# A feed-forward block between two chunks: ScalarE modulates and rounds, VectorE makes the low half in two steps, and three pieces of work change places

## The chip, the cores and the metric

One core of one Trainium2 chip runs the whole kernel. The metric is the device time of one execution in microseconds. Three runs of the kernel before took 1843.95, 1845.81 and 1848.05 us, so the median is 1845.81 us. The profiled execution took 1845.5 us.

The engines are named as the profile names them: PE is TensorE (matrix products; PEld is its loading of weights), DVE is VectorE, ACT is ScalarE, POOL is GpSimd, and SP issues the DMAs.

## The reference, cut to what matters

A transformer layer is computed whose norms are modulated by a condition vector. x is 4 x 1024 x 512 in fp32.

```python
mod = (silu(c) @ wmod).reshape(4, 6, 1, 512)      # sa, ca, ga, sb, cb, gb
h = layernorm(x) * (1 + ca) + sa
x = x + ga * attention(h)                          # 16 heads, scores * mask, then softmax
h = layernorm(x) * (1 + cb) + sb
gate, up = split(h @ w_gu.T)                       # w_gu: 2816 x 512, 4-bit values, one scale per 128 inputs
y = (silu(gate) * up) @ w_down.T                   # w_down: 512 x 1408
x = x + gb * (y / sqrt(mean(y * y) + 1e-6))
```

(ga and gb are first moved away from zero.) The change lies in the last five lines, the feed-forward block.

## The kernel before, in words

The attention part ends at about 1070 us. The feed-forward block then works on 8 chunks of 512 tokens. Every fp32 product is built from rounded operands: a number is split into a high half (rounded to fp32r) and a low half (what the rounding left), and two or three matmuls are added in PSUM.

One chunk runs through 11 windows, j = 0 to 10, one for each 128 rows of gate and up. A window has eight units `("gu", j, w, g)`: w is 0 for gate and 1 for up, g is the group of 128 inputs with a scale of its own. PE makes a unit with two matmuls (L1727: high half, low half of h). Each unit fills one of four PSUM banks in turn, and each is emptied, with its scale, by one instruction: units with g = 0 and 1 by ACT (L1805), those with g = 2 and 3 by DVE (L1920). POOL adds the two sums (`join`, L1662), ACT applies silu (L1820), POOL multiplies gate and up (`multiply`, L1669), ACT rounds the product to its high half (`high`, L1815) and POOL makes the low half (`low`, L1655). Two windows later PE multiplies by w_down (`down`, L1736) into four banks `ps_y`, one for each 128 tokens.

The order within a window is written out by hand for each engine, and each engine works through its list strictly in order. PE's is: units (0,0) and (0,2), down for tokens 0; (0,1) and (0,3), down for tokens 1; (1,0) and (1,2), down for tokens 2; (1,1) and (1,3), down for tokens 3 (numbers in brackets are w and g). A unit waits until the bank four units back is empty.

Between two chunks lies what this document calls **the turn**. PE transposes the normalised tokens of the next chunk into the four banks (L1717), in the order k = 0, 2, 1, 3 (`TURNS`). Each transposed bank has to be modulated (times 1 + cb, plus sb, both one number for each partition), rounded and split into `h_part[0]` and `h_part[1]`:

- DVE modulates the bank in place (`hidden_full`, L1902);
- ACT copies the bank into `h_part[0]`, which rounds it (`hidden_high`, L1785). In ACT's list two of these stand ahead of `high` of window 10, and two behind it;
- DVE subtracts, bank minus `h_part[0]`, into `h_part[1]` (`hidden_low`, L1908); this also frees the bank and lets PE start the unit that uses this k.

DVE's list in the turn is full(0), full(2), low(0), full(1), low(2), full(3), low(1), low(3). Meanwhile PE has 12 matmuls of `down` for window 9.

In the first windows of the next chunk the old chunk is finished. In window 0 PE makes the last `down` (window 10). ACT squares and sums `ps_y` for tokens 0 and 1 (L1825); DVE does the same for tokens 2 and 3 with bn_stats, bn_aggr and a tiny scalar_tensor_tensor (`mean_square`: L1928, L1931, L1934), at the end of its window 0. POOL turns the four sums into 1/rms (`root`: L1643, L1646, L1649), in its window 0 ahead of `multiply`. DVE scales `ps_y` by it (`scaled`, L1943) and adds it to x (`output`, L1949), tokens 0 and 1 at the end of its window 1, tokens 2 and 3 in window 2. PE's `down` of window 2, which starts a new sum in `ps_y`, waits for `scaled`.

There are seven such turns; the first chunk's own turn is written elsewhere (L1378 to L1383) and is not touched.

## Time and profile before

| | us |
|---|---|
| median of three runs (lowest, highest) | 1845.81 (1843.95, 1848.05) |
| the profiled execution | 1845.5 |
| its span, first to last instruction | 1843.7 |
| PE busy in the span | 1726.9 (94%) |
| DVE busy | 1207.4 (65%) |
| ACT busy | 864.7 (47%) |
| POOL busy | 841.3 (46%) |

The span is the time between the first and the last instruction on record; 1.8 us of the execution lie outside it. A busy time is the sum of an engine's instructions. PE's granted clock is given as a share of full speed: 1.00 is 2.4 GHz, 0.50 is 1.2 GHz. In a list of waits or in a timeline, "[0.82 <-POOL act_part L1655]" behind an instruction means that its engine stood idle for 0.82 us just before it, and that POOL's instruction on line 1655, which writes act_part, ended the wait.

### The profile page before, as it was taken

What the parts mean: (1) busy time and instruction counts of PE and PEld (TensorE: products, weight loads), DVE (VectorE), ACT (ScalarE), POOL (GpSimd) and SP (SyncE); (2) the same over time, 40 slices, a digit from 0 to 9 for tenths busy, and PEclk for the clock granted to TensorE, in tenths of its full rate; (3) what the DMA queues carried; (4) which work ended last, traced back from release to release, by engine and by line L of the source; (5) the groups of instructions that cost most, each with busy time, mean ns of one, the idle gap of its engine ahead of it and who ended that gap; (6) DMA issues with size and microseconds to landing.
All of it is one profiled execution on the core that took longest, in us unless ns stands there. A gap on an engine that the chain in (4) does not pass through costs nothing. (4 is left out here: it accounts for less than half of the span.)

```text
span 1843.7 us, 30577 instructions
## 1 busy us (share of the span) xinstructions
PE 1726.9 (94%) x9562; PEld 1199.3 (65%) x9562; DVE 1207.4 (65%) x2664; ACT 864.7 (47%) x1646; POOL 841.3 (46%) x836
## 2 busy tenths in 40 slices
PE   7999999979999999999999869999999999999986
PEld 6787787745555555555555437777777777777765
DVE  6736678567777777777777444656666666666664
ACT  2322232245555555555555434545454545454553
POOL 3100000044444544444454335666666666665675
PEclk9989999979999999999999989999999999999998
DMA  7557655555555555455453343020202020202000
GB/s 278 194 173 235 219 196 176 197 110 137 126 141 120 132 137 137 113 128 125 112 122 86 97 99 96 12 86 13 87 12 86 12 83 16 80 18 74 1 23 23
DMA packets 156317, 198.83 MB, mean 108 GB/s; under 512 B 14195, under 2 KB 80755, under 8 KB 155647
## 3 DMA queue, kind: packets, MB, share of 16 engines
q1 hardware_dynamic: 155646, 196.48, 37.5%
q8 instruction: 65, 1.06, 0.2%
q14 instruction: 94, 0.76, 0.1%
q10 hardware_dynamic: 512, 0.53, 0.1%
HBM read 117.78 MB, written 78.66 MB: 107 GB/s over the span
## 5 line engine op out<-in xcount | busy, mean ns | idle before, releaser
L1305 ACT ACTIVATE probsT<-ps_st 128x512 f32<-128x512 f32 (+3 forms) x768 | 336.6, 492 | 279.5 <-PE ps_st L1168 235.0
L1727 PE MATMUL bank<-h_part,guT 128*128 128x512 f32 x1408 | 396.8, 405 | 42.4 <-ACT acc L1805 13.3
L1920 DVE SCALAR_TENSOR_TENSOR acc<-bank,gsc,acc 128x512 f32<-128x512 f32 x352 | 263.8, 750 | 210.1 <-ACT acc L1805 134.1
L1727 PEld LDWEIGHTS bank<-h_part,guT 128*128 128x128 f32 x1408 | 268.7, 193 | 118.0 <-DVE acc L1920 22.9
L1736 PE MATMUL ps_y<-dnT,act_part 128*128 128x512 f32 x1056 | 305.8, 403 | 13.4 <-POOL act_part L1655 8.3
L187 DVE CUSTOM_DVE_ANT_0 ps_r<-ps_r,lower 128x128 f32<-128x128 f32 (+1 forms) x480 | 224.8, 512 | 114.6 <-PE ps_r L174 110.9
L1662 POOL TENSOR_TENSOR acc<-acc,second 128x512 f32<-128x512 f32 x176 | 231.6, 1322 | 145.4 <-DVE acc L1920 144.2
L1168 PE MATMUL ps_st<-qstack,kstack 98*128 98x512 f32 (+2 forms) x768 | 285.3, 389 | 6.2 <-DMA qstack<-cT 5.0
L1736 PEld LDWEIGHTS ps_y<-dnT,act_part 128*128 128x128 f32 x1056 | 201.3, 193 | 66.3 <-POOL act_part L1655 11.7
L174 PE MATMUL ps_r<-kstack,qstack 96*128 96x512 f32 (+1 forms) x720 | 239.9, 365 | 0.0
L1168 PEld LDWEIGHTS ps_st<-qstack,kstack 98*128 98x128 f32 x768 | 143.8, 190 | 144.2 <-issue 70.2
L609 PE MATMUL ps_proj<-h_part,w_part 128*128 128x512 f32 x768 | 192.1, 403 | 0.1
L190 DVE TENSOR_REDUCE mx<-ps_r 128x1 f32<-128x512 f32 x240 | 155.3, 682 | 44.1 <-PE ps_r L174 42.6
L1805 ACT ACTIVATE second<-bank,gsc 128x512 f32<-128x512 f32 x176 | 121.0, 688 | 119.3 <-PE bank L1727 118.1
L1805 ACT ACTIVATE acc<-bank,gsc 128x512 f32<-128x512 f32 x176 | 119.7, 680 | 110.0 <-PE bank L1727 106.2
L1085 POOL TENSOR_SCALAR_AFFINE_SELECT probsT<-probsT 128x512 f32<-128x512 f32 x128 | 81.2, 635 | 191.9 <-ACT probsT L1305 191.9
L609 PEld LDWEIGHTS ps_proj<-h_part,w_part 128*128 128x128 f32 x768 | 144.2, 191 | 35.5 <-DVE h_part L714 1.2
L1190 PE MATMUL ps_o<-probsT,v_sb 128*32 128x512 f32 (+3 forms) x1536 | 163.6, 497 | 2.5 <-ACT probsT L1305 0.3
L1188 PE MATMUL ps_sum<-probsT,ones 128*32 128x512 f32 (+3 forms) x1536 | 159.8, 486 | 0.0
L1655 POOL TENSOR_TENSOR act_part<-acc,act_part 128x512 fp32r<-128x512 f32 x88 | 113.4, 1288 | 91.1 <-ACT act_part L1815 79.7
L174 PEld LDWEIGHTS ps_r<-kstack,qstack 96*128 96x128 f32 x720 | 135.2, 191 | 24.6 <-DVE mx L190 8.7
L1669 POOL TENSOR_TENSOR acc<-acc 128x512 f32<-128x512 f32 x88 | 115.3, 1310 | 14.2 <-POOL acc L1662 13.2
(156 smaller groups left out, 2047.2 us busy)
## 6 DMA issues: line engine op xcount, KB each, us to landing
qstack<-q_hi SPq DMA_DIRECT2D x64, 256.0 KB, 4.4
kstack<-k_hi SPq DMA_DIRECT2D x64, 256.0 KB, 5.7
xh<-in_L_attn_x_dram SPq DMA_DIRECT2D x32, 256.0 KB, 4.5
q_hi<-qk_out SPq DMA_DIRECT2D x32, 256.0 KB, 2.2
q_lo<-qk_out SPq DMA_DIRECT2D x32, 256.0 KB, 2.6
k_hi<-qk_out SPq DMA_DIRECT2D x32, 256.0 KB, 2.1
k_lo<-qk_out SPq DMA_DIRECT2D x32, 256.0 KB, 2.4
v_rows<-v_out SPq DMA_DIRECT2D x32, 256.0 KB, 2.0
```

The lines of the kernel that those rows point to most:

```text
L174: ins = pe.matmul(bank[:, a * width:(a + 1) * width], qstack[m % 2][0:STACK_K, h, i * P:(i + 1) * P], kstack[m % 2][0:STACK_K, h, first:fi ...
L187: ins = dve.tensor_tensor_reduce(row, row, lower[:, HALF - valid:HALF], 1.0, 0.0 if i < QT - 1 else LOWEST, ALU.mult, ALU.max, accum_out=to)
L609: ins = pe.matmul(bank[:], w[:, c * P:(c + 1) * P], h, start=(z == 0), stop=(z == 3 * KC - 1))
L1168: pe.matmul(ps_st[u % RING][:, at:HALF], kstack[n % 2][0:ROWS, h, j * P:(j + 1) * P], qstack[n % 2][0:ROWS, h, half * HALF + at:(half + 1) ...
L1188: ins = pe.matmul(ps_sum[rows, cols:HALF], ones[:], probsT[blk % RING][:, h, cols:HALF], start=(j == 0), stop=last)
L1190: ins = pe.matmul(ps_o[rows, cols:HALF], v_sb[n % 2][:, j, rows], probsT[blk % RING][:, h, cols:HALF], start=(j == 0), stop=last)
L1305: act.activation(probsT[blk % RING][:, h, at:HALF], ps_st[u % RING][:, at:HALF], ACT.Exp).then_inc(exp_done, 1)
L1662: pool.tensor_tensor(acc[j % 3][:, w, :], acc[j % 3][:, w, :], second[j % 2][:, w, :], ALU.add).then_inc(summed, 1)
L1727: ins = pe.matmul(span.bank(unit)[:], guT[:, g, o:o + P], h_part[y][:, g, :], start=(y == 0), stop=(y == 1))
L1736: ins = pe.matmul(ps_y[a][:], act_part[x][:, j % 3, a * P:(a + 1) * P], dnT[y][:, j, :], start=(j == 0 and z == 0), stop=(j == IC - 1 and ...
L1805: act.activation(to[:, w, :], span.bank(unit)[:], ACT.Copy, scale=gsc[:, o:o + 1]).then_inc(act_freed, 1)
L1920: dve.scalar_tensor_tensor(out=a, in0=span.bank(unit)[:], scalar=gsc[:, o:o + 1], in1=a, op0=ALU.mult, op1=ALU.add).then_inc(dve_freed, 1)
```

## The change

`hidden_full` is gone. ACT now modulates and rounds in one instruction, from the transposed bank straight into `h_part[0]`: Identity with scale and bias, each a pointer to one number for each partition. DVE makes the low half in two steps: `hidden_rest` computes bank times scale minus `h_part[0]` into a new SBUF buffer `h_rest` (and frees the bank), `hidden_low` adds the bias into `h_part[1]`. PE's first units wait for `hidden_low` by a semaphore of its own. ACT's waits in `hidden_high` are now on PE.

In POOL's window 0, `multiply` comes ahead of `root`. On DVE, `mean_square` is cut into three: the two bn_stats and then the two bn_aggr stay at the end of window 0, and the two tiny instructions move into window 1, behind the first bank that DVE empties there.

```diff
                     join(span, n, j, 0)
                     join(span, n, j, 1)
+                    multiply(n, j)
                     if j == 0 and ending is not None:
                         root(ending)
-                    multiply(n, j)
...
                     if j == 0 and w == 0 and ("tr", g) in span.kind.at:
-                        pe.wait_ge(dve_freed, span.dve_freed(("tr", g)))
+                        pe.wait_ge(h_low, KC * (n - 1) + TURNS.index(g) + 1)
...
-                def hidden_high(n, k):
-                    act.wait_ge(h_full, KC * n + TURNS.index(k) + 1)
+                def hidden_high(span, n, nb, k):
+                    act.wait_ge(filled, span.full(("tr", k)))
+                    if k == TURNS[0]:
+                        act.wait_ge(filled, span.full(("gu", IC - 1, 1, 3)))
                     fence(act)
-                    act.activation(h_part[0][:, k, :], ps_of_turn(k)[:], ACT.Copy).then_inc(h_hi, 1)
+                    act.activation(h_part[0][:, k, :], ps_of_turn(k)[:], ACT.Identity, scale=modT[:, CB, k, bass.ds(nb, 1)], bias=modT[:, SB, k, bass.ds(nb, 1)]).then_inc(h_hi, 1)
...
-                def hidden_full(span, n, nb, k):
-                    dve.wait_ge(filled, span.full(("tr", k)))
+                def hidden_rest(n, nb, k):
+                    z = TURNS.index(k)
+                    dve.wait_ge(h_hi, KC * n + z + 1)
+                    if z >= 2:
+                        dve.wait_ge(h_low, KC * (n - 1) + z - 1)
                     fence(dve)
-                    dve.tensor_scalar(ps_of_turn(k)[:], ps_of_turn(k)[:], modT[:, CB, k, bass.ds(nb, 1)], modT[:, SB, k, bass.ds(nb, 1)],
-                                      ALU.mult, ALU.add).then_inc(h_full, 1)
+                    dve.scalar_tensor_tensor(out=h_rest[z % 2][:], in0=ps_of_turn(k)[:], scalar=modT[:, CB, k, bass.ds(nb, 1)], in1=h_part[0][:, k, :].bitcast(F32),
+                                             op0=ALU.mult, op1=ALU.subtract).then_inc(dve_freed, 1)
-                def hidden_low(n, k):
-                    dve.wait_ge(h_hi, KC * n + TURNS.index(k) + 1)
+                def hidden_low(span, n, nb, k):
+                    dve.wait_ge(dve_freed, span.dve_freed(("tr", k)))
                     fence(dve)
-                    dve.tensor_tensor(h_part[1][:, k, :], ps_of_turn(k)[:], h_part[0][:, k, :].bitcast(F32), ALU.subtract).then_inc(dve_freed, 1)
+                    dve.tensor_scalar(h_part[1][:, k, :], h_rest[TURNS.index(k) % 2][:], modT[:, SB, k, bass.ds(nb, 1)], None, ALU.add).then_inc(h_low, 1)
...
                     evict(span, n, j, 0, 2)
+                    if ending is not None and j == 1:
+                        for a in range(2, NT):
+                            mean_square(ending[0], a)
...
                     if ending is not None and j == 0:
-                        mean_square(ending[0], 2)
-                        mean_square(ending[0], 3)
+                        for a in range(2, NT):
+                            output_statistics(ending[0], a)
+                        for a in range(2, NT):
+                            output_aggregate(ending[0], a)
```

DVE in the turn of the steady loop, before. `bank` is the transposed bank, `h_part_3877` the high half, `h_part_3878` the low half, `modT` the modulation.

```order
L1902 ISA
L1902 TENSOR_SCALAR bank<-bank,modT 128x512
L1900 REGISTER_ALU
L1902 ISA
L1902 TENSOR_SCALAR bank<-bank,modT 128x512
L1908 TENSOR_TENSOR h_part_3878<-bank,h_part_3877 128x512
L1900 REGISTER_ALU
L1902 ISA
L1902 TENSOR_SCALAR bank<-bank,modT 128x512
L1908 TENSOR_TENSOR h_part_3878<-bank,h_part_3877 128x512
```

The same place on DVE now:

```order
L1911 ISA
L1911 SCALAR_TENSOR_TENSOR h_rest<-bank,modT,h_part_3877 128x512
L1911 ISA
L1911 SCALAR_TENSOR_TENSOR h_rest<-bank,modT,h_part_3877 128x512
L1915 REGISTER_ALU
L1917 ISA
L1917 TENSOR_SCALAR h_part_3878<-h_rest,modT 128x512
L1909 ISA
L1911 ISA
L1911 SCALAR_TENSOR_TENSOR h_rest<-bank,modT,h_part_3877 128x512
L1915 REGISTER_ALU
L1917 ISA
```

The places in the list are the same, but the first instruction for each k, which needed only PE's bank before, now reads ACT's `h_part_3877`, and the second reads the SBUF buffer `h_rest` and a pointer instead of the PSUM bank.

POOL in window 0 of the next chunk, before. `acc` holds the sums, `ss` the four sums of squares, `rrms` the result of `root`.

```order
L1662 TENSOR_TENSOR acc<-acc,second 128x512
L1641 ISA
L1643 TENSOR_SCALAR ms<-ss 128x2
L1646 TENSOR_SCALAR ms<-ss 128x2
L1649 TENSOR_TENSOR rrms<-ms,half_neg 128x4
L1666 ISA
L1667 ISA
L1669 TENSOR_TENSOR acc<-acc 128x512
```

The same place on POOL now, up to `low` of window 0:

```order
L1668 ISA
L1669 ISA
L1671 TENSOR_TENSOR acc<-acc 128x512
L1643 ISA
L1645 TENSOR_SCALAR ms<-ss 128x2
L1648 TENSOR_SCALAR ms<-ss 128x2
L1651 TENSOR_TENSOR rrms<-ms,half_neg 128x4
L1657 TENSOR_TENSOR act_part<-acc,act_part 128x512
```

The product (now L1671) moved ahead of the three instructions of `root`, which stand between it and `low`.

DVE from the end of window 0 on, before. `yst` and `ymv` are the statistics of `ps_y`.

```order
L1928 BN_STATS yst<-ps_y 128x6
L1929 ISA
L1931 BN_AGGR ymv<-yst 128x2
L1934 SCALAR_TENSOR_TENSOR ss<-ymv 128x1
L1926 REGISTER_ALU
L1928 BN_STATS yst<-ps_y 128x6
L1929 REGISTER_ALU
L1931 BN_AGGR ymv<-yst 128x2
L1934 SCALAR_TENSOR_TENSOR ss<-ymv 128x1
L1912 REGISTER_ALU
L1914 REGISTER_ALU
L1920 SCALAR_TENSOR_TENSOR acc<-bank,gsc,acc 128x512
```

The same place on DVE now:

```order
L1936 BN_STATS yst<-ps_y 128x6
L1934 REGISTER_ALU
L1936 BN_STATS yst<-ps_y 128x6
L1939 ISA
L1941 BN_AGGR ymv<-yst 128x2
L1939 REGISTER_ALU
L1941 BN_AGGR ymv<-yst 128x2
L1921 REGISTER_ALU
L1923 REGISTER_ALU
L1929 SCALAR_TENSOR_TENSOR acc<-bank,gsc,acc 128x512
L1947 SCALAR_TENSOR_TENSOR ss<-ymv 128x1 x2
```

The first bank of window 1 (now L1929) is emptied ahead of the two tiny instructions, and the statistics no longer alternate with what depends on them.

## Rows read from the trace of the kernel before

**Rows 1.** Groups by line on PE, 1100 to 1800 us: count, busy, mean ns, idle before.

```profile
L1727 PE MATMUL bank<-h_part,guT 128*128 128x512 f32 x1335 | 375.0, 403 | 31.3 <-ACT acc L1805 13.3 <-DVE acc L1920 13.2 <-DMA dnT<-dnT_lo 4.6
L1736 PE MATMUL ps_y<-dnT,act_part 128*128 128x512 f32 x991 | 287.1, 402 | 10.7 <-POOL act_part L1655 5.6 <-DVE o_tmp L1943 5.1
```

**Rows 2.** Timeline of PE around the second turn: start, length, instruction, idle before.

```profile
1278.47 1.21 PE L1727 MATMUL bank<-h_part,guT 128*128 128x512 f32 x4
1280.50 0.96 PE L1736 MATMUL ps_y<-dnT,act_part 128*128 128x512 f32 x3 [0.82 <-POOL act_part L1655]
...
1290.29 1.66 PE L1727 MATMUL bank<-h_part,guT 128*128 128x512 f32 x6 [1.67 <-DVE acc L1920]
1293.69 0.73 PE L1727 MATMUL bank<-h_part,guT 128*128 128x512 f32 x2 [1.74 <-ACT acc L1805]
...
1296.15 1.65 PE L1736 MATMUL ps_y<-dnT,act_part 128*128 128x512 f32 x3 [0.82 <-DVE o_tmp L1943]
...
1303.28 1.09 PE L1727 MATMUL bank<-h_part,guT 128*128 128x512 f32 x4
```

**Rows 3.** Windows: busy time of the engines, then PE's granted clock and the DMA's.

```profile
1296.00:1299.40 3.40, 3.25 (x8) 2.58 (x9) 3.40 (x5) 1.70 (x4) 2.50 (x2) 0.50 0.14 55
1388.20:1395.00 6.80, 6.02 (x15) 4.56 (x15) 6.71 (x9) 2.61 (x5) 4.83 (x5) 0.50 0.21 78
...
1755.00:1770.00 15.00, 9.90 (x38) 6.33 (x37) 11.71 (x18) 6.33 (x11) 10.54 (x10) 1.00 0.09 35
```

**Rows 4.** Timeline of PE, first transposes of the turns 1, 2, 3 and 7.

```profile
1179.67 0.65 PE L1717 MATMUL bank<-ident,xhat 128*128 128x128 f32 x4
...
1273.40 0.65 PE L1717 MATMUL bank<-ident,xhat 128*128 128x128 f32 x4
...
1366.45 0.64 PE L1717 MATMUL bank<-ident,xhat 128*128 128x128 f32 x4
...
1740.46 0.62 PE L1717 MATMUL bank<-ident,xhat 128*128 128x128 f32 x4
```

**Rows 5.** Timeline of PE behind the seventh turn.

```profile
1766.78 0.73 PE L1727 MATMUL bank<-h_part,guT 128*128 128x512 f32 x2 [0.76 <-DVE acc L1920]
...
1769.84 1.09 PE L1727 MATMUL bank<-h_part,guT 128*128 128x512 f32 x4
```

**Rows 6.** Timeline of DVE, ACT and POOL in the second turn.

```profile
1275.05 1.53 DVE L1902 TENSOR_SCALAR bank<-bank,modT 128x512 f32<-128x512 f32 x2
...
1276.10 1.20 ACT L1785 ACTIVATE h_part<-bank 128x512 fp32r<-128x512 f32 x2
...
1276.87 1.30 POOL L1669 TENSOR_TENSOR acc<-acc 128x512 f32<-128x512 f32 x1 [0.18 <-POOL acc L1662]
...
1278.36 0.63 ACT L1815 ACTIVATE act_part<-acc 128x512 fp32r<-128x512 f32 x1 [1.06 <-POOL acc L1669]
```

**Rows 7.** One line each: least, median and greatest duration in ns.

```profile
L1805 ACT ACTIVATE second<-bank,gsc x176: 676/688/693, 1094.9 to 1820.6; 128x512 f32<-128x512 f32 x176
...
L1897 DVE TENSOR_SCALAR xhat<-x,mv,rstd x28: 529/856/1628, 1165.8 to 1735.8; 128x512 f32<-128x512 f32 x28
...
L1949 DVE TENSOR_TENSOR x<-x,o_tmp x32: 676/805/1785, 1202.9 to 1840.5; 128x512 f32<-128x512 f32 x32
```

**Rows 8.** Timeline of DVE, ACT and POOL in windows 0 and 1 behind the second turn.

```profile
1286.78 1.30 POOL L1662 TENSOR_TENSOR acc<-acc,second 128x512 f32<-128x512 f32 x1 [1.94 <-DVE acc L1920]
...
1287.68 0.41 DVE L1934 SCALAR_TENSOR_TENSOR ss<-ymv 128x1 f32<-128x1 f32 x1
...
1289.48 0.75 DVE L1920 SCALAR_TENSOR_TENSOR acc<-bank,gsc,acc 128x512 f32<-128x512 f32 x1
...
1289.96 1.02 POOL L1649 TENSOR_TENSOR rrms<-ms,half_neg 128x4 f32<-128x4 f32 x1 [0.18 <-POOL ms L1646]
...
1292.43 0.63 ACT L1815 ACTIVATE act_part<-acc 128x512 fp32r<-128x512 f32 x1 [3.92 <-POOL acc L1669]
...
1295.35 1.40 DVE L1943 SCALAR_TENSOR_TENSOR o_tmp<-ps_y,rrms,gate_of 128x512 f32<-128x512 f32 x2
```

More of the change, by code:

```diff
@@ L1450, in adaln_block @@
             yg = sb("yg", [P, D], F32)
+            h_rest = [sb(f"h_rest{i}", [P, TOK], F32) for i in range(2)]
             acc = [sb(f"acc{i}", [P, 2, TOK], F32) for i in range(3)]
@@ L1469, in adaln_block @@
             dve_freed = sem("dve_freed")
+            h_low = sem("h2_low")
             summed = sem("summed")
@@ L1849, in steady @@
                     for k in TURNS[:2]:
-                        hidden_high(t + 1, k)
+                        hidden_high(span, t + 1, nb, k)
                     high(t, IC - 1, True)
                     for k in TURNS[2:]:
-                        hidden_high(t + 1, k)
+                        hidden_high(span, t + 1, nb, k)
                     for j in range(EARLY_J):
@@ L1920, in evict, with output_statistics, output_aggregate @@
                     dve.scalar_tensor_tensor(out=a, in0=span.bank(unit)[:], scalar=gsc[:, o:o + 1], in1=a, op0=ALU.mult, op1=ALU.add).then_inc(dve_freed, 1)
+                def output_statistics(t, a):
+                    dve.wait_ge(down_done, NT * (IC * t + IC - 1) + a + 1)
+                    fence(dve)
+                    dve.bn_stats(yst[:, a - 2, :], ps_y[a][:]).then_inc(yst_self, 1)
+                def output_aggregate(t, a):
+                    dve.wait_ge(yst_self, 2 * t + a - 1)
+                    fence(dve)
+                    dve.bn_aggr(ymv[:, a - 2, :], yst[:, a - 2, :]).then_inc(ymv_self, 1)
                 def mean_square(t, a):
                     z = a - 2
-                    dve.wait_ge(down_done, NT * (IC * t + IC - 1) + a + 1)
-                    fence(dve)
-                    dve.bn_stats(yst[:, z, :], ps_y[a][:]).then_inc(yst_self, 1)
-                    dve.wait_ge(yst_self, 2 * t + z + 1)
-                    fence(dve)
-                    dve.bn_aggr(ymv[:, z, :], yst[:, z, :]).then_inc(ymv_self, 1)
                     dve.wait_ge(ymv_self, 2 * t + z + 1)
@@ L1989, in hidden @@
                 def hidden(span, n, nb):
-                    hidden_full(span, n, nb, TURNS[0])
+                    hidden_rest(n, nb, TURNS[0])
                     for p in range(1, KC):
-                        hidden_full(span, n, nb, TURNS[p])
-                        hidden_low(n, TURNS[p - 1])
-                    hidden_low(n, TURNS[-1])
+                        hidden_rest(n, nb, TURNS[p])
+                        hidden_low(span, n, nb, TURNS[p - 1])
+                    hidden_low(span, n, nb, TURNS[-1])
                 def opening():
@@ L2011, in closing @@
                         window(Span(CLOSING, t), t, j)
+                    for a in range(2, NT):
+                        output_statistics(t, a)
+                    for a in range(2, NT):
+                        output_aggregate(t, a)
                     for a in range(2, NT):
```

## The prediction

> **What bounds the kernel now.** I read the busy shares first, then the groups by line on PE, then the timeline of one turn. PE is busy for 94% of the span, so only the places where it stands idle, or runs at half clock, can give time back. The groups by line show where it is idle in the feed-forward block: 31.3 us ahead of the gate and up matmuls (4.6 of them a DMA at the start) and 10.7 us ahead of the down matmuls [rows 1]. That is 37.4 us, about 5.3 us for each of seven turns, and the timeline shows that nearly all of it falls within 18 us of a turn. In the second turn, which I take as the pattern (the others repeat it), PE waits five times [rows 2]: 0.82 us for POOL's low half of window 10; 1.67 us for a bank that DVE empties late, because it stands behind the statistics; 1.74 us for a bank that ACT empties late, because ACT's list waits for POOL's product, which stands behind `root`; 0.16 us (not among the rows); and 0.82 us for DVE's `scaled`.
>
> Then comes a second price. From 1296.0 us on the granted clock is 0.50, which is 1.2 GHz, for 3.4 us [rows 3]; what PE did before the fall was stand idle for 4.4 of the 7.5 us from 1288.6 on. Six of the seven turns have such a fall; three of them last 6.8 us (one of them is shown), three 3.4 us, and behind the seventh turn the clock is 1.00 throughout [rows 3].
>
> A falling clock costs less than it seems, since DVE is late there anyway. The seventh turn shows it: with full clock, PE stands 0.76 us before unit (1,2) of window 2, waiting for DVE [rows 5]. From the first transpose to the start of window 3 it takes 1769.84 - 1740.46 = 29.38 us; the second turn, with its 3.4 us at half clock, takes 1303.28 - 1273.40 = 29.88 us [rows 2, 4, 5]. The long falls cost more: the six periods between the transposes of turns 1 and 7 have a mean of (1740.46 - 1179.67) / 6 = 93.47 us, the one behind the second turn has 1366.45 - 1273.40 = 93.05 us [rows 4], so a mean turn is 0.42 us longer than the pattern.
>
> **First part: the modulation.** Removed are four `hidden_full` for each turn (two took 1.53 us [rows 6]). They stood beside PE's 12 down matmuls, and PE was not held by them: it went on at 1278.47 straight behind those matmuls [rows 2]. So removing them gains PE nothing. What is added is a dependence: DVE's first step for each k now waits for ACT.
>
> ACT's Identity does not occur in this trace in this form. Below it stands the copy it replaces, two in 1.20 us, 0.60 each [rows 6]; ACT's eviction with one pointer takes 0.69 [rows 7]. One pointer thus costs 0.1 us; with two I take 0.78, between 0.60 and 0.90. DVE's first step is like the eviction of a bank, 0.75 [rows 8]. Its second step is a tensor_scalar from SBUF to SBUF, as L1897 is: 0.53 us at least and 1.63 at most [rows 7]; I take 0.53, because POOL is idle where it falls, and keep 1.63 as the upper end.
>
> Now the turn, in the pattern's times. ACT starts k = 0 at 1276.10 as before [rows 6] and is done at 1276.88, k = 2 at 1277.6. DVE's steps for them run from 1277.0 to 1278.45, then the low half of k = 0 to 1278.9 (POOL's product ends at 1278.17, so the way is free). PE starts at 1278.97 instead of 1278.47. The next place decides. The low half of k = 2 is behind the first step of k = 1 in DVE's list, and that one now waits for ACT. ACT does k = 1 only behind `high`, which waits for POOL's product and starts at 1278.36 [rows 6]. So: `high` to 1278.99, ACT's k = 1 to 1279.68, plus 0.14 for the signal (such a step takes 0.06 from DVE to PE and 0.19 from POOL to ACT [rows 2, 6, 8]), DVE's first step to 1280.57, low half of k = 2 to 1281.02, PE's second unit at 1281.08. Two matmuls later the `down` of window 10 starts, at 1281.64 instead of 1280.50 [rows 2]; the 0.82 us for POOL are swallowed by the new wait. The low halves of k = 1 and 3 follow at 1282.4 and 1282.8 and hold PE for another 0.1. PE is **1.2 us late** behind the turn, and everything that follows with it. With the copy's 0.60 it would be 0.9; with a low half of 1.63 us, 2.3.
>
> At this place a rule of the Trainium skill speaks against the change. The rows show for the same kind of DVE instruction 0.53 us at the least and 1.63 us at the most [rows 7]. The page "SBUF — State Buffer", section "Who interferes with whom", says that a tensor_scalar in a two-port mode and a GpSimd instruction exclude each other for a whole instruction, the first to start going first, while a DVE instruction with one SBUF input and no such mode is left alone. By it the old low half (one operand in PSUM) could not meet POOL and the new one can: if it did, the turn would cost the 2.3 us.
>
> **Second part: POOL's product ahead of root, and the split statistics.** All times here are still the pattern's; the 1.2 us are added at the end. POOL's last sum of window 0 ends at 1286.78 + 1.30 = 1288.08 [rows 8]. The product now starts 0.18 later, takes 1.30 [rows 6], and ACT's `high` follows 0.19 later, at 1289.75 instead of 1292.43 [rows 8]: **2.68 us earlier**. ACT's next eviction frees the bank for which PE waited until 1293.69, and with DVE's two evictions behind it the `scaled` of token tile 0, at 1295.35 [rows 8]. This whole chain moves by 2.68, if nothing else is late:
>
> - DVE's eviction ahead of PE's 1290.29 comes earlier too. It stood at 1289.48, behind the chain of stats, aggregate and tiny step, run twice; the second run took the 1.39 us from 1288.09 on [rows 8]. Now the tiny steps and most of the waits between the links are gone from there. I take 1.3 us, between 0.4 (one tiny step) and 1.39: PE goes on at 1289.0, at the latest at 1289.9, instead of 1290.29.
> - The two tiny instructions come behind it. The first took 0.41 before and ended with POOL's sum, at 1288.09 [rows 8]; now it lies under POOL's product, to 1289.57, and holds DVE for 0.8 us. DVE's next eviction still ends at 1290.55, and PE is through with its unit at 1291.1, when ACT's bank comes free (1293.69 - 2.68 = 1291.01). It costs 0.1 at most.
> - `root` now stands behind the product and ends with its 1.02 us [rows 8] at about 1291.3, 0.3 us later than before, still ahead of the first `scaled` at 1292.67. The low half of window 0 behind it ends at 1292.6, ahead of PE's `down`.
>
> So `scaled` lets PE go on at 1296.15 - 2.68 = 1293.47.
>
> **What is late next.** From there PE needs 12 matmuls to unit (1,2) of window 2, at 0.23 us ((1.09 - 0.40) / 3 [rows 1, 2]): 1296.3. That unit needs a bank that DVE empties behind two `scaled` and two `output`. The `scaled` end at 1294.1. An `output` takes 0.68 us alone and 1.78 behind a POOL instruction [rows 7]. POOL has four instructions of 1.3 us in a row behind `root`, so both outputs meet one: 3.5 us, to 1297.5; with the eviction of 0.75, PE goes on at 1298.2, after a wait of 1.9 us. From there window 3 starts 1769.84 - 1766.78 = 3.06 us later [rows 5], at 1301.26; with the 1.2 us of the turn, at 1302.46. The pattern had 1303.28: **0.82 us** gained.
>
> The clock comes on top. Of the 4.4 us that PE stood idle between 1288.6 and the fall, some 2.3 are left; the new waits lie spread (1.6 us in the turn, 1.9 us in window 2). I expect the falls to go, or to lie where PE waits for DVE. Then the long falls go as well, and a turn is 0.82 + 0.42 = 1.24 us shorter than the mean one: 7 x 1.24 = 8.7 us. Against the profiled execution's 1845.5 us that is 1836.8; its own time is 0.3 us under the median. Nothing else changes: the end of the kernel has the same statistics with the same last matmul ahead of them, and SP's stores, which wait for `output`, go out earlier with nobody behind them.
>
> **Rivals.**
>
> *The falls of the clock stay.* They have come in six turns of seven, and PE's idle time in a turn is not smaller (some 6 us). Against it, half of the idling just ahead of the fall is gone. Then the gain is what the seventh turn would have: 29.38 against 1302.46 - 1273.40 = 29.06, 0.32 us, times 7: 1843.3 us. The Trainium skill's page "TensorE: Matmul & The Clock Gate", section "A second HAM failure mode: psum-queue depth-cycling", speaks for this one: there short idle times between groups of matmuls, while banks are cycled, were enough to make the clock swing. The falls of six turns agree with it, the seventh does not. I put the meeting of a low half with POOL here too: 1.1 us more for each turn leaves 0.14 x 7 = 1 us, 1844.5. Together 22%.
>
> *The outputs find POOL idle.* If one of the two does, 1.1 us less for each turn: 7 x 2.3 = 16 us, 1829. For it: by my times POOL's second sum starts at 1293.9 and the first output at 1294.1, which is close. 13%.
>
> *Slower: the new wait in the turn pulls the clock down.* PE now idles for 0.5 and 1.6 us within 3 us there, behind transposes. A fall of 3.4 us at that place lies where PE is not held by anyone and costs 1.7 us whole; if the falls in window 2 stay as well, a turn is 1.7 - 0.32 = 1.4 us longer: 1855. Against it: the wait of 0.82 us at this place was followed by no fall before [rows 2, 3], and the seventh turn bore all its waits without one. It decides once the granted clock is 0.50 in the five us behind the turn. 13%.
>
> **How the numbers follow.** Forecast 52%, falls stay or low half late 22%, outputs free 13%, slower 13%. The predicted time is 1837. The range for eight in ten reaches from 1827, where one output is free and the turn costs only 0.9, to 1847, which takes in the rival that changes nothing and a part of the slow one. A measurement here tells 0.2%, 3.7 us, from no change, so faster begins at 1842.1. The forecast and the free outputs make 65%, the second case 22%, the slow one 13%.
>
> **What would show it.** In the profile of the changed kernel: the down matmuls of window 10 some 1.1 us later behind the transposes, with a wait of about 1.6 us for DVE's low half ahead of them; ACT's Identity at 0.78 us; the wait of 1.74 us for ACT's eviction gone, and the 1.67 us for DVE's down to about 0.5; a wait of nearly 2 us ahead of unit (1,2) in window 2, for DVE behind `output`; a granted clock of 1.00 through most turns; 92.2 us from transposes to transposes. I am wrong if the clock still falls in six turns, if it falls right behind the turn, or if DVE's order in the turn holds PE for more than 2 us.

## The result, and the profile of the changed kernel

The changed kernel is faster: 1835.81 us (median of 7 runs, 1832.97 to 1839.71) against 1845.67 us (7 runs, 1843.95 to 1848.05) before, a ratio of 0.9948 [0.9935, 0.9961]. The median lies 1.2 us below the 1837 that was predicted. The profiled execution took 1839.71 us (span 1838.0) and is the longest of its seven.

First the waits of PE between 1100 and 1800 us: line and tile waited for, us in total, how often, the longest.

```profile
PE bank L1729 <- DVE acc L1929: 14.7, 23, 1.5
PE bank L1729 <- DVE h_part L1917: 13.2, 14, 1.5
PE ps_y L1738 <- DVE o_tmp L1956: 6.4, 7, 0.9
PE bank L1729 <- DMA dnT<-dnT_lo: 4.5, 1, 4.5
```

Before, the two lines of this block waited 31.3 and 10.7 us, of which 13.3 was for ACT's eviction and 5.6 for POOL's low half [rows 1]. Both are gone. New is 13.2 us for `h_part`, the low halves that DVE now makes in two steps: two waits in each of seven turns. So PE idles hardly less than before in these two lines (33.2 + 6.4 = 39.6 us against 42.0); the waits lie elsewhere, at another price.

The timeline of PE in the second turn (start, length, instruction, idle before it) answers to [rows 2]:

```profile
1269.73 0.65 PE L1719 MATMUL bank<-ident,xhat 128*128 128x128 f32 x4
...
1275.41 0.73 PE L1729 MATMUL bank<-h_part,guT 128*128 128x512 f32 x2 [0.46 <-DVE h_part L1917]
1277.56 0.73 PE L1729 MATMUL bank<-h_part,guT 128*128 128x512 f32 x2 [1.43 <-DVE h_part L1917]
1278.13 0.86 PE L1738 MATMUL ps_y<-dnT,act_part 128*128 128x512 f32 x3
...
1286.81 2.66 PE L1729 MATMUL bank<-h_part,guT 128*128 128x512 f32 x8 [0.43 <-DVE acc L1929]
1289.65 0.74 PE L1729 MATMUL bank<-h_part,guT 128*128 128x512 f32 x2 [0.18 <-DVE acc L1929]
1291.29 0.93 PE L1738 MATMUL ps_y<-dnT,act_part 128*128 128x512 f32 x3 [0.91 <-DVE o_tmp L1956]
...
1295.74 0.72 PE L1729 MATMUL bank<-h_part,guT 128*128 128x512 f32 x2 [1.44 <-DVE acc L1929]
...
1298.80 1.09 PE L1729 MATMUL bank<-h_part,guT 128*128 128x512 f32 x4
```

Counted from the first transpose, the down matmuls of window 10 start at +8.40 (before: 1280.50 - 1273.40 = +7.10) and window 3 at +29.07 (before +29.88; forecast +29.06). Of the two large waits of windows 0 and 1 the one of 1.67 us for DVE has shrunk to 0.43, and the one of 1.74 for ACT is gone (the 0.18 us answers to a wait of 0.16 before); the wait ahead of unit (1,2) of window 2 is there.

The other engines in the same turn, first around the modulation, then behind it:

```profile
1272.45 1.43 ACT L1790 ACTIVATE h_part<-bank,modT 128x512 fp32r<-128x512 f32 x2
1273.46 1.42 DVE L1911 SCALAR_TENSOR_TENSOR h_rest<-bank,modT,h_part 128x512 f32<-128x512 f32 x2 [2.00 <-ACT h_part L1790]
1274.80 0.48 DVE L1917 TENSOR_SCALAR h_part<-h_rest,modT 128x512 fp32r<-128x512 f32 x1
1275.26 1.43 ACT L1790 ACTIVATE h_part<-bank,modT 128x512 fp32r<-128x512 f32 x2
1276.29 0.75 DVE L1911 SCALAR_TENSOR_TENSOR h_rest<-bank,modT,h_part 128x512 f32<-128x512 f32 x1 [1.01 <-ACT h_part L1790]
1276.95 0.48 DVE L1917 TENSOR_SCALAR h_part<-h_rest,modT 128x512 fp32r<-128x512 f32 x1
...
1286.01 1.28 POOL L1671 TENSOR_TENSOR acc<-acc 128x512 f32<-128x512 f32 x1 [0.18 <-POOL acc L1664]
1287.48 0.63 ACT L1820 ACTIVATE act_part<-acc 128x512 fp32r<-128x512 f32 x1 [1.21 <-POOL acc L1671]
1290.41 1.40 DVE L1956 SCALAR_TENSOR_TENSOR o_tmp<-ps_y,rrms,gate_of 128x512 f32<-128x512 f32 x2
1291.72 3.30 DVE L1962 TENSOR_TENSOR x<-x,o_tmp 128x512 f32<-128x512 f32 x2
1294.94 0.74 DVE L1929 SCALAR_TENSOR_TENSOR acc<-bank,gsc,acc 128x512 f32<-128x512 f32 x1
```

The low half at 1276.95 is the one for which PE waits 1.43 us. It stands behind the first step at 1276.29, and that one behind ACT's second pair at 1275.26. `scaled` starts at +20.68 instead of 1295.35 - 1273.40 = +21.95 [rows 8].

Last the clock. Each row is a stretch with the busy time of PE, PEld, DVE, ACT and POOL, then PE's granted clock: behind the second turn, in window 2, and behind the turns 5 and 6.

```profile
1278.50:1282.00 3.50, 3.50 (x16) 2.58 (x15) 2.11 (x4) 1.28 (x3) 0.70 (x1) 1.00 0.00 0
1290.00:1300.00 10.00, 7.65 (x32) 5.43 (x31) 10.00 (x13) 4.29 (x7) 7.01 (x7) 1.00 0.14 55
1556.60:1560.00 3.40, 3.40 (x9) 2.62 (x10) 1.51 (x3) 0.69 (x1) 0.49 (x1) 0.51 0.00 0
1648.90:1652.20 3.30, 3.30 (x8) 2.62 (x9) 2.20 (x4) 0.00 (x0) 0.00 (x0) 0.50 0.00 0
```

The falls in window 2, which six of seven turns had before [rows 3], are gone from all seven. But in turns 5 and 6 the clock now goes to half, 1.2 GHz, right behind the turn, where PE is busy throughout. Window 3 starts at +29.20, 29.07, 29.20 and 29.08 in the first four turns, at +30.75 and +30.41 in the two with a fall. Odd turns run some 0.1 us longer than even ones, so the fifth is set beside the first and third and the sixth beside the second and fourth: a fall there costs 1.3 to 1.6 us. The seventh turn has none, and its window 3 starts at +28.55.

### The profile page after: what moved, and what is told of

Its sections match the earlier page's. It is cut to its first block and busy times, and to the rows that moved or that the text cites. A ratio compares the mean times of both kernels' runs of the same rounds, so it can differ in the third digit from the quotient of the medians.

```text
span 1838.0 us, 30613 instructions
## 1 busy us (share of the span) xinstructions
PE 1723.7 (94%) x9562; PEld 1191.1 (65%) x9562; DVE 1203.2 (65%) x2664; ACT 868.7 (47%) x1646; POOL 843.0 (46%) x836
## 5 line engine op out<-in xcount | busy, mean ns | idle before, releaser
L1929 DVE SCALAR_TENSOR_TENSOR acc<-bank,gsc,acc 128x512 f32<-128x512 f32 x352 | 263.5, 749 | 190.5 <-ACT acc L1810 121.6
L1729 PEld LDWEIGHTS bank<-h_part,guT 128*128 128x128 f32 x1408 | 263.4, 191 | 127.7 <-DVE acc L1929 30.6
L1738 PE MATMUL ps_y<-dnT,act_part 128*128 128x512 f32 x1056 | 301.8, 399 | 9.0 <-DVE o_tmp L1956 6.4
L1671 POOL TENSOR_TENSOR acc<-acc 128x512 f32<-128x512 f32 x88 | 115.5, 1312 | 15.5 <-POOL acc L1664 14.4
```

Source lines behind the costliest of these rows:

```text
L1729: ins = pe.matmul(span.bank(unit)[:], guT[:, g, o:o + P], h_part[y][:, g, :], start=(y == 0), stop=(y == 1))
L1738: ins = pe.matmul(ps_y[a][:], act_part[x][:, j % 3, a * P:(a + 1) * P], dnT[y][:, j, :], start=(j == 0 and z == 0), stop=(j == IC - 1 and ...
L1929: dve.scalar_tensor_tensor(out=a, in0=span.bank(unit)[:], scalar=gsc[:, o:o + 1], in1=a, op0=ALU.mult, op1=ALU.add).then_inc(dve_freed, 1)
```

## The experiments

The kernels were run in three sets, each beside its own runs of the kernel before, whose median was 1845.11, 1845.06 and 1845.83 us. "Before" and "after" are the two kernels compared above. The first four kernels take the change apart.

**The modulation alone.** The order of `multiply` and `root` and the statistics are those of before; the new modulation stays.

```diff
-                    multiply(n, j)
                     if j == 0 and ending is not None:
                         root(ending)
+                    multiply(n, j)
...
-                            output_statistics(ending[0], a)
...
-                            output_aggregate(ending[0], a)
+                        mean_square(ending[0], 2)
+                        mean_square(ending[0], 3)
```

> The kernel before with the first part of the change alone: ACT modulates and rounds, DVE makes the low half in two steps; POOL's product stays behind root, the statistics stay whole. Theory (each part is a chain of waits of its own): the turn puts PE 1.2 us late and nothing takes that back, so 7 x 1.2 = 8.4 us slower than before, about 1854, and more if the clock falls right behind the turn as well as in window 2. Rival (the first part is itself a gain, since DVE has less work in the turn and the low halves are shorter): 1840 or less. A second rival (the delay in the turn is swallowed by the later waits of windows 1 and 2): within 2 us of before.

Measured: 1860.19 us (1856.86 to 1862.72), ratio 1.0083 [1.0070, 1.0097]: 15 us slower than before. The waits of PE:

```profile
PE bank L1729 <- DVE h_part L1917: 13.1, 14, 1.5
PE bank L1729 <- DVE acc L1929: 12.4, 13, 1.7
PE bank L1729 <- ACT acc L1810: 12.3, 7, 1.8
```

And two stretches of the clock, right behind the second turn and in window 2:

```profile
1281.30:1284.70 3.40, 3.40 (x10) 2.65 (x9) 1.81 (x4) 0.69 (x1) 0.00 (x0) 0.50 0.00 0
1298.40:1301.80 3.40, 3.22 (x8) 2.57 (x9) 3.40 (x5) 1.62 (x4) 2.44 (x2) 0.50 0.17 63
```

The 13 us for `h_part` are added to the old waits, and the clock falls twice in this turn. Four of the seven turns have a fall right behind the turn, and all seven one in window 2. So the first part by itself costs seven delays of about 1.45 us (10 us) and four falls of about 1.35 (5 us: window 1 starts at +15.5 to 15.6 in those turns and at +14.2 in the fifth and sixth), close to the 15 us measured.

**The second part alone, and its two halves.** One kernel has `multiply` ahead of `root` and the split statistics with the old modulation; one has `multiply` first and nothing else; one has only the split.

```diff
+                    multiply(n, j)
                     if j == 0 and ending is not None:
                         root(ending)
-                    multiply(n, j)
```

> The kernel before with the second part alone: POOL's product ahead of root, statistics split; the modulation as before. Theory: PE starts window 0 at 5.07 us behind the first transpose as before (not 5.68), window 1 at 12.74 (not 14.2), window 3 at about 27.7 instead of the mean 30.2 of before: 7 x 2.5 = 17.8 us faster than before, about 1828, which beats both kernels; no fall of the clock right behind the turn. Rival (the gain of the change is only that its waits lie spread, so that the clock holds; with the first part gone the clock falls again): 1836 to 1842, with falls of the clock in window 2.

> The kernel before with one edit alone: POOL's product ahead of root. Theory: this edit carries nearly all of the second part, since the long chain (product, ACT's high, ACT's eviction, DVE's scaled) hangs on it; DVE's late eviction (1.67 us of wait) stays, but it lies ahead of the chain's end: 0.3 to 0.6 us for each turn worse than both edits together, 1830 to 1833. Rival (both edits are needed, as DVE's late eviction then holds PE and everything behind it): 1838 or more.

> The kernel before with one edit alone: the statistics split and the tiny instructions moved into window 1. Theory: PE's wait for DVE's bank falls from 1.67 to about 0.5 us, but PE then waits as much longer for ACT's bank, whose list still stands behind root; root itself ends later by some tenths, as the sums come later: within 3 us of before. Rival (this wait counts for itself): 7 x 1.2 = 8 us faster, 1838.

Measured: both together 1826.50 us (1823.6 to 1827.8), ratio 0.9902 [0.9887, 0.9917]; `multiply` first alone 1827.99 (1827.44 to 1828.52), 0.9907 [0.9892, 0.9922]; the split alone 1844.43 (1838.4 to 1848.59), 0.9991 [0.9981, 1.0001], no change. By the medians the second part alone is 9 us faster than the changed kernel. No turn of the first two kernels has a fall of the clock, and in both window 3 starts 27.7 us behind the first transpose. Over all seven turns the granted clock of the second part alone is 1.00:

```profile
1170.00:1780.00 610.00, 581.10 (x2495) 452.63 (x2494) 397.97 (x576) 307.28 (x505) 407.10 (x333) 1.00 0.14 45
```

PE's rows with a wait in windows 0 to 2 show why the split is worth nothing. First those of `multiply` first alone, then those of the split alone:

```profile
1286.35 2.58 PE L1727 MATMUL bank<-h_part,guT 128*128 128x512 f32 x10 [1.67 <-DVE acc L1920]
1289.71 0.96 PE L1736 MATMUL ps_y<-dnT,act_part 128*128 128x512 f32 x3 [0.77 <-DVE o_tmp L1943]
1294.06 0.73 PE L1727 MATMUL bank<-h_part,guT 128*128 128x512 f32 x2 [1.32 <-DVE acc L1920]
```

```profile
1288.49 1.65 PE L1727 MATMUL bank<-h_part,guT 128*128 128x512 f32 x6 [0.43 <-DVE acc L1920]
1292.97 2.12 PE L1727 MATMUL bank<-h_part,guT 128*128 128x512 f32 x4 [2.83 <-ACT acc L1805]
1295.42 1.65 PE L1736 MATMUL ps_y<-dnT,act_part 128*128 128x512 f32 x3 [0.34 <-DVE o_tmp L1947]
```

The split does shorten the first wait, from 1.67 to 0.43 us. Without the moved product PE then waits 2.83 us for ACT in place of 1.74 [rows 2]. With the moved product PE waits later for DVE's outputs, whether it came early or not. As far as these runs can tell (the intervals of the first two overlap), all of the second part's gain is the one line that puts `multiply` ahead of `root`.

**The new wait in the turn, removed in part.** If the wait comes from DVE's order, both first steps that need nothing late can stand ahead: rest, rest, low, low for each pair.

```diff
-                    hidden_rest(n, nb, TURNS[0])
-                    for p in range(1, KC):
+                    for p in (0, 2):
                         hidden_rest(n, nb, TURNS[p])
-                        hidden_low(span, n, nb, TURNS[p - 1])
-                    hidden_low(span, n, nb, TURNS[-1])
+                        hidden_rest(n, nb, TURNS[p + 1])
+                        hidden_low(span, n, nb, TURNS[p])
+                        hidden_low(span, n, nb, TURNS[p + 1])
```

> The changed kernel with DVE's list in the turn in another order: rest(0), rest(2), low(0), low(2), rest(1), rest(3), low(1), low(3); before it was rest(0), rest(2), low(0), rest(1), low(2), rest(3), low(1), low(3). Nothing else. Theory (the delay in the turn comes from low(2) standing behind rest(1), which waits for ACT behind POOL's product): PE's wait of 1.6 us at its second unit goes; what is left is POOL's low half of window 10 and about 0.5 us for low(1). Window 1 starts at about 13.3 us behind the first transpose instead of 14.2, no fall of the clock right behind the turn: 6 to 9 us faster than the changed kernel, 1827 to 1830. Rival (the delay comes from the longer chain ACT then DVE as such, about 0.6 us for each k): PE still waits 1 us or more for low(1) and low(3), 1833 to 1836.

Measured: 1834.33 us (1831.7 to 1835.02), 0.9942 [0.9930, 0.9955], some 4 us above what the theory expected and inside the range of its rival. PE's waits:

```profile
PE bank L1729 <- DVE h_part L1917: 7.1, 14, 0.8
PE ps_y L1738 <- POOL act_part L1657: 2.1, 7, 0.4
```

And PE's timeline in the second turn, whose first transpose starts at 1270.37:

```profile
1276.04 1.19 PE L1729 MATMUL bank<-h_part,guT 128*128 128x512 f32 x4 [0.43 <-DVE h_part L1917]
1277.50 0.96 PE L1738 MATMUL ps_y<-dnT,act_part 128*128 128x512 f32 x3 [0.28 <-POOL act_part L1657]
1278.86 1.18 PE L1729 MATMUL bank<-h_part,guT 128*128 128x512 f32 x4 [0.39 <-DVE h_part L1917]
```

The wait of 1.43 us is gone; in its place stand one for POOL and one for the next low half, so the turn still costs more than half as much (window 1 starts at +13.4 in the even turns and +13.9 in the odd ones; 12.74 before, 14.2 in the changed kernel), and no turn of this trace has a fall. Against the changed kernel's median of the first comparison this is only 1.5 us, less than two sets can tell apart. So both were run again on one chip:

> The changed kernel once more, beside the three others of this set. Theory (what scatters from run to run is the number of falls of the clock right behind the turn): 1833 to 1840, and the traced run shows between none and three such falls; its waits on PE are those of the first trace to a tenth. Rival (the falls there were an accident of one run): no fall and 1833 or less in all runs.

> The kernel with the low halves in pairs once more, now beside the changed kernel in the same set, as its median was only 1.5 us lower than the changed kernel's of another set. Theory (the order in the turn is worth 0.5 to 0.9 us for each turn, and the falls behind the turn that it avoids come on top): 4 to 8 us faster than the changed kernel of this set. Rival (the two are alike, the wait only changes its name): within 2 us of it.

Measured: the changed kernel 1839.57 us (1835.09 to 1845.27), 0.9963 [0.9948, 0.9977]; the pairs 1834.68 (1832.99 to 1835.39), 0.9940 [0.9927, 0.9953]. The pairs come out the same in both sets; the changed kernel's median is 3.8 us higher than in the first, though the intervals of the two ratios overlap. No turn of the pairs' second trace has a fall either:

```profile
1170.00:1780.00 610.00, 577.57 (x2469) 447.18 (x2468) 387.45 (x572) 307.59 (x501) 402.63 (x329) 1.00 0.14 45
```

The changed kernel's profiled execution took 1845.27 us and has a fall right behind five of its seven turns (turns 1 and 3 to 6), two more than the expectation allowed for. The fourth turn, first in the first trace of the changed kernel, then in this one, with the clock behind it:

```profile
1462.56 0.73 PE L1729 MATMUL bank<-h_part,guT 128*128 128x512 f32 x2 [1.43 <-DVE h_part L1917]
```

```profile
1466.66 1.20 PE L1729 MATMUL bank<-h_part,guT 128*128 128x512 f32 x2 [1.42 <-DVE h_part L1917]
...
1466.70:1470.00 3.30, 3.30 (x8) 2.62 (x9) 2.20 (x4) 0.01 (x1) 0.00 (x0) 0.50 0.00 0
```

And PE's waits of this second execution, 1100 to 1800 us:

```profile
PE bank L1729 <- DVE acc L1929: 14.6, 23, 1.5
PE bank L1729 <- DVE h_part L1917: 13.1, 14, 1.5
```

The same wait, once with two matmuls at full clock (0.73 us) behind it and once at half (1.20), and these waits of all turns together agree to a tenth of a microsecond. Of the 5.6 us between the two executions 1.2 lie ahead of the first turn (its first transpose is at 1178.65 instead of 1177.41); the other 4.3 go with three more falls, 1.4 us each.

**What is late next: DVE's outputs.** The remaining runs start from the second part alone and move the two outputs of window 1, behind which unit (1,2) of window 2 waits. First into window 2, with the two buffers as they are:

```diff
                     if finishing:
+                        output(ending[0], ending[1], 0)
                         scaled(ending[0], ending[2], 2)
                     evict(span, n, j, 0, 3)
                     if finishing:
+                        output(ending[0], ending[1], 1)
                         scaled(ending[0], ending[2], 3)
...
-                        for a in range(2):
-                            output(t, i, a)
```

> The second part alone, with two buffers for the scaled tiles as before, but output 0 stands behind the eviction of unit (0,2) of window 2 and output 1 behind that of (0,3), instead of both ahead of window 2. Theory (PE's wait of 1.5 us ahead of unit (1,2) is DVE's two outputs): that wait goes, and half or more of it comes back as waits of down for scaled 2 and 3, which each stand behind an output: 1 to 5 us faster than the second part alone, 1822 to 1826. Rival (it all comes back): 1826 to 1828.

Measured: 1829.46 us (1827.93 to 1830.11), 0.9908 [0.9895, 0.9920], window 3 at +27.8 to 28.06 in the first six turns. The time lies above the theory's range and above the rival's, and within the noise of the second part alone. The wait went to the down matmuls:

```profile
PE ps_y L1736 <- DVE o_tmp L1947: 17.4, 21, 1.2
```

Before the move this wait was 5.8 us in all. With two buffers the other two `scaled` need the outputs first, and PE needs the `scaled`. So the wait was moved, not removed. Four buffers let all four outputs go behind the evictions that PE needs, with the split and without it:

```diff
-            o_tmp = [sb(f"o_tmp{i}", [P, D], F32) for i in range(2)]
+            o_tmp = [sb(f"o_tmp{i}", [P, D], F32) for i in range(NT)]
...
-                        output(ending[0], ending[1], 2)
+                        for a in range(2):
+                            output(ending[0], ending[1], a)
...
-                        output(ending[0], ending[1], 3)
+                        for a in range(2, NT):
+                            output(ending[0], ending[1], a)
```

> The second part alone (modulation as before), and DVE's four outputs moved behind: o_tmp has four buffers, all four scaled run at their places, outputs 0 and 1 stand behind the eviction of unit (1,2) of window 2, outputs 2 and 3 behind that of (1,3). Theory (PE's wait of 1.5 us ahead of unit (1,2) of window 2 is the two outputs, each held up by a POOL instruction): that wait goes and window 3 starts at 26.0 us behind the first transpose instead of 27.7: 7 x 1.6 = 11 us faster than the second part alone, 1815 to 1817. Rival (DVE is behind altogether in window 2, and the wait only moves to a later unit, since the outputs still have to be done): 1822 to 1827, with a new wait of 1 us or more in windows 2 to 4.

> As the kernel with the outputs behind, but with the statistics whole, as before the change. Theory (the split was worth nothing only because DVE's outputs held PE afterwards): without that wait the split shows its 0.2 us of the first scaled for each turn, 1 to 2 us slower than with the split. Rival (the split counts by the 0.8 us by which window 2 starts earlier with it): 5 us slower than with the split.

Measured: 1832.03 us (1830.97 to 1838.84), 0.9935 [0.9921, 0.9948], and without the split 1830.99 (1829.0 to 1833.44), 0.9925 [0.9912, 0.9938]. Window 3 now starts at +25.7, as expected, yet the kernel is slower than the second part alone. With the split, the waits of DVE and of PE show where it went:

```profile
DVE yg L1876 <- DMA gate_of<-gates_all: 12.2, 3, 4.4
```

```profile
PE bank L1727 <- DVE yg L1876: 6.9, 3, 2.7
```

And the clock, 37 us behind the first transpose of the fifth turn:

```profile
1582.60:1589.40 6.80, 6.11 (x14) 4.84 (x15) 4.18 (x7) 0.69 (x1) 2.55 (x2) 0.50 0.46 152
```

SP's list has the four stores, which wait for the outputs, ahead of the next batch's gate. Later outputs make a later gate, DVE waits for it, PE for DVE, and the clock falls. The last kernel therefore puts the gate ahead of the stores:

```diff
-                    else:
-
-                        sp.wait_ge(x1_done, NT * t + NT)
-                        fence(sp)
-                        load_gate(GA, nb, ga_loaded)
...
+                    if s == 0 and (not isinstance(t, int) or t + 2 < FSTEPS):
+                        sp.wait_ge(x1_done, NT * (t + 1) + NT)
+                        fence(sp)
+                        load_gate(GA, b + 1, ga_loaded)
```

> The kernel with the outputs behind, and SP loads the next batch's gate ahead of the four stores instead of behind them. Theory (what took the gain back are the three turns in which DVE waits up to 4.4 us for that gate, because its load stands behind stores that wait for the late outputs, and the falls of the clock that follow): DVE's wait for the gate goes, no fall of the clock 37 us behind the turn, 8 to 12 us faster than the kernel with the outputs behind, 1820 to 1824, which beats the second part alone (1826.5) by 3 us or more. Rival (DVE is simply behind in windows 2 and 3 when its outputs come late): the waits of 0.6 and 1.3 us in those windows stay, 1826 to 1829.

Measured: 1822.45 us (1817.35 to 1822.91), 0.9865 [0.9847, 0.9883], the fastest of all. DVE's wait for the gate is not in its trace any more. PE's waits for DVE's evictions are 9.1 us, as they were with the gate behind the stores (9.2) and against 15.4 in the second part alone:

```profile
PE bank L1726 <- DVE acc L1919: 9.1, 24, 1.1
PE ps_y L1735 <- DVE o_tmp L1944: 5.8, 7, 0.9
PE ps_y L1735 <- POOL act_part L1654: 5.6, 7, 0.8
```

## Why the prediction was right, and where it was not

**The sum for a turn without a fall was right.** Window 3 at +29.07 to 29.20 against +29.06, and 92.31 to 92.68 us from transposes to transposes (mean of four 92.43) against 92.2. That window 3 agrees to 0.02 us in the second turn is luck in part, as two terms miss by 0.2 us in opposite directions: DVE's first `scaled` comes later than forecast (+20.68 against 1292.67 + 1.2 - 1273.40 = +20.47), and the two outputs behind it are shorter (3.30 against 3.5).

**The time as a whole** is luck in part too. The profiled execution has two falls that the forecast did not have (1.6 and 1.3 us), and it has its first transpose at 1177.41 us instead of 1179.67 [rows 4], 2.3 us earlier in a part that the change does not touch. In the thirteen traces this first transpose lies between 1174.6 and 1179.7 us, so up to 5 us of scatter arise ahead of the first turn. The changed kernel's second set has a median of 1839.57 us, 2.6 above the forecast.

**The moved product.** ACT's `high` starts 0.19 us behind it, as forecast, and `scaled` 1.27 us earlier behind the transpose in spite of a turn that is about 1.45 longer: 2.7 us, against 2.68. That this is the whole gain of the second part was not forecast, but shown by the three kernels above: 18.6 us with the split, 17.1 without, and the intervals overlap.

**The split.** Its 1.3 us were real (1.67 to 0.43, 1.24) and they paid nothing. The prediction did not count them in the end either, since its path went through `scaled` and the outputs; but it did not say that half of the second part could be left out.

**The next late thing.** The outputs took 3.30 us for two, forecast 3.5, and unit (1,2) started at +26.01, where the forecast had 1298.2 + 1.2 - 1273.40 = +26.0. The wait there is 1.44 us and not 1.9, because PE came half a microsecond later than forecast. The start is set by DVE, so it was right even so.

**The turn's delay was set too small.** The term was 1.2 us; +8.40 against +7.10 gives 1.30 at the down of window 10, where the working had 1.14, and window 1 starts 14.16 to 14.27 us behind the transpose in the first four turns, 12.74 before: 1.4 to 1.5. (The seventh has 13.74 against 12.60: 1.14.) Its parts, Identity 0.77 (forecast 0.78), first step 0.75 (0.75), second step 0.48 (0.53), were right or below. Too small was the way from ACT to DVE: ACT's first of the second pair ends at about 1276.03 and DVE's step starts at 1276.29, 0.26 us instead of 0.14. The 0.14 is what the seventh turn shows (0.15 us). In the six turns before it, DVE's sequencer runs a register operation for this step, whose pointers are addressed through the loop's variable (`bass.ds(nb, 1)`): 24 in all, four for each of these turns and none in the seventh.

```profile
L1911 DVEq FUSED_REGOPS  x24: 57/57/64, 1181.0 to 1648.8; - x24
```

In the second turn it stands at 1276.2, between ACT's end and the step, so it is part of the way; whether it is all of the additional 0.1 us was not tested. Another 0.07 us lie between the low half and PE (1276.95 + 0.48 = 1277.43 to 1277.56, 0.13 instead of 0.06). One term of the sum differs from the one named: it counts 0.69 us for ACT's k = 1 where 0.78 had been taken. The trace bears the shorter one out, since that instruction starts 0.09 us before `high` ends (1275.26 against 1274.72 + 0.63). The second step took 475 to 486 ns in all 28 cases, so the low half never waited for POOL. The Trainium skill, page "SBUF — State Buffer", section "Who interferes with whom", which the prediction weighed, lets a tensor_scalar of this kind wait when a GpSimd instruction has gone first. The outputs, with two inputs in SBUF, agree with what it says of those (0.67 us at the least, 3.30 for two here); that a low half met a POOL instruction which was already running no trace shows. In the pairs seven of 28 overlap POOL's low half, which starts 0.3 us after them, and they take 0.48 us like the others.

**The step that failed: the falls of the clock.** They were expected to go. They went from window 2, in all seven turns, but they came back right behind the turn, in two turns of one trace and in five of the other. That is the rival that was to make the kernel slower, at its price (forecast 1.7, measured 1.3 to 1.6 in the first trace), but only in some turns, and without the falls in window 2. The point from which it decides was named rightly, clock 0.50 within five microseconds behind the turn; its 13% was a low chance for a mechanism that then took part in the time. That the new wait brings these falls is shown from two sides: with it and the old order they are there in four turns, without it (second part alone) in none; and with the pairs, where no wait in the turn is over 1 us, in none of two traces, with a time 4.9 us under the changed kernel's on the same chip, of which the shorter turn is a part. Against the argument used, that the old wait of 0.82 us was followed by no fall, stands that the new ones are 0.46 and 1.43 us within 2.2 us, 1.89 together.

What decides between a turn with and one without a fall is open: the waits are the same to 0.02 us in the fourth turn of both traces. The two executions also differ in when their turns come (first transposes at 1177.41 and 1178.65 us); whether that decides was not tested. The length of the long wait does not: in the three traces with this turn (the changed kernel's two and the modulation alone) falls follow in 6 of 9 odd turns, where it is 1.51 to 1.54 us, and in 5 of 9 even ones, where it is 1.42 or 1.43. The seventh turn has slightly shorter waits (about 0.29 and 1.36 us) and shows no fall in any of the three, too little for a rule. The Trainium skill's page "TensorE: Matmul & The Clock Gate", section "A second HAM failure mode: psum-queue depth-cycling", tells of a clock that swings under short idle times between groups of matmuls; the seven turns agree with it, in two and five cases. That the executions without a profile scatter by 7 to 10 us for the same reason was not tested. On record is their mean granted clock: 0.976 and 0.977 in the two longest of the first seven, 0.980 to 0.982 in the other five. So the longer ones spent more time at half clock, but where does not follow from it, and the scatter ahead of the first turn is a rival.

**The change as a whole.** The prediction added its parts and forecast one gain of 8.7 us. The runs show a loss and a gain of about twice that size: the first part costs 15 us by itself, the second gains 18.6. The sum is not 3.5 but 9.9: beside the old order the first part costs 15.1 us, beside the new one 1835.81 - 1826.50 = 9.3 by the changed kernel's first set, which is about seven delays alone, and 1839.57 - 1826.50 = 13.1 by its second. The number of falls behind the turn differs (four in the trace of the first part alone, two and five in those of the changed kernel); how much of the difference that is was not tested. That the first part, about 1.45 us in each of seven turns, is a pure loss stood in the working (it gains PE nothing, since the four `hidden_full` lay beside the down matmuls); the trace bears it out.

Expectations on the experiments missed as well. The pairs came out 4 to 7 us above the theory, since behind the removed wait stood POOL's low half, which is ready as early as before the change (down of window 10 at +7.13 against +7.10), and the next low half, held by ACT's second pair. In the odd turns DVE there starts its next first step some 0.7 us behind ACT (0.5 in the seventh), not 0.25; why is open. Four buffers were to gain 1.6 us for each turn. At window 3 the gain was there (2.0 us), but in the odd turns it was given back at a gate that stands behind the stores in SP's list, and a part in all turns to later waits of PE: 0.4 to 0.65 us for DVE in window 3, and 0.9 to 1.2 us for ACT in turns 2 and 4. Even with the gate ahead only 0.7 of the 2.0 us are left from one turn's transposes to the next (90.16 us in the mean, 90.88 in the second part alone). Without the split the outputs behind were to be 1 to 2 us slower than with it; they came out 1.0 us faster, with intervals that overlap. `multiply` first alone came out 2 us below its 1830 to 1833.

## What to carry to other kernels

An operation that is hidden costs nothing, and replacing it by a chain between two engines can cost more than it ever took: before an instruction in an in-order list is given a new wait, look at what stands behind it and at who waits for that. Of a change with several edits, run each alone: here one of them gains and the other loses, and a single line holds all the gain. When a wait is removed by making something later, follow that something through every queue behind it, down to the DMA lists.

## What the runs showed of the hardware

- Between executions of one program, with waits for the other engines that agree to a tenth of a microsecond over the whole block, the granted clock fell behind two turns in one and behind five in the other. A fall behind the turn lasted 3.4 us at 1.2 GHz and cost 1.3 to 1.6 us where PE had no other wait.
- An instruction of DVE on one column is no small thing beside POOL: the 128x1 step took 0.21 to 0.22 us in nine cases and 0.62 to 0.73 in the other seven, the first one of each turn, which began early under POOL's product and ended with it (1286.67 + 0.63 and 1286.01 + 1.28 us, both 1287.3). Two 128x512 additions took 3.30 us instead of twice 0.67.
- ACT's 128x512 activation from PSUM took 0.590 us without a pointer, 0.688 with one and 0.766 with two: 0.08 to 0.10 us for each.
